# Reordering the side work of a selective-scan stage beside its 128 states

**Profiler page.** One profiled execution on the slowest core, in us unless ns is written; L12 is line 12 of the kernel. 1 busy time (PEld: TensorE's weight loads), 2 busy tenths in 40 slices (PEclk: granted clock), 3 DMA queues, 4 the chain that ended last, 5 costly groups with the idle time before them and its releaser, 6 DMA issues. The chain is left out here.

```text
span 2679.7 us, 34770 instructions
## 1 busy us (share of the span) xinstructions
PE 2355.8 (88%) x12026; PEld 1741.7 (65%) x12026; DVE 1859.1 (69%) x3478; ACT 1423.0 (53%) x3017; POOL 989.3 (37%) x785
## 2 busy tenths in 40 slices
PE   6677677699799999999979999688898887899998
PEld 3455566588698999999967777233333333677776
DVE  5646555777666666666567776488888887777776
ACT  6221222399444445445355555565555554778787
POOL 4000000021222222222215556588888886222222
PEclk8668898899899999999989999799888998999999
DMA  4000000000000000000011222222232221011112
GB/s 181 0 1 0 1 1 0 1 1 1 17 1 1 1 1 1 1 1 1 1 64 45 61 63 63 63 83 80 77 84 83 79 82 39 14 44 48 44 48 59
DMA packets 47551, 96.46 MB, mean 36 GB/s; under 512 B 5120, under 2 KB 9232, under 8 KB 46864
## 3 DMA queue, kind: packets, MB, share of 16 engines
q1 hardware_dynamic: 47344, 94.22, 11.6%
q0 software_dynamic: 32, 0.02, 0.0%
HBM read 91.34 MB, written 2.88 MB: 35 GB/s over the span
## 5 line engine op out<-in xcount | busy, mean ns | idle before, releaser
L194 PE MATMUL ps<-TMPr 128*128 128x512 f32 (+4 forms) x3840 | 956.9, 401 | 72.9 <-DVE TMPr L210 34.7
L194 PEld LDWEIGHTS ps<-TMPr 128*128 128x128 f32 (+3 forms) x3840 | 719.3, 191 | 327.4 <-issue 118.8
L214 POOL TENSOR_TENSOR TMP<-TMP 128x512 f32<-128x512 f32 (+2 forms) x496 | 631.8, 1298 | 670.6 <-ACT TMP L205 464.3
L194 PE MATMUL ps<-TMP 128*128 128x65 f32 (+5 forms) x4352 | 518.3, 287 | 1.2 <-DVE TMP L209 0.5
L194 PEld LDWEIGHTS ps<-TMP 128*128 128x128 f32 (+3 forms) x4352 | 473.6, 191 | 54.4 <-issue 25.9
L194 PE MATMUL ps<-TMP,W 128*128 128x512 f32 (+5 forms) x720 | 379.3, 651 | 86.4 <-POOL TMP L214 36.1
L205 ACT ACTIVATE TMP<-ps,W 128x256 f32<-128x256 f32 (+2 forms) x528 | 283.2, 583 | 312.4 <-DVE TMP L210 184.2
L210 DVE TENSOR_TENSOR TMP<-ps,TMP 128x512 f32<-128x512 f32 (+1 forms) x434 | 252.5, 603 | 110.7 <-PE ps L194 60.2
L194 PEld LDWEIGHTS ps<-TMP,W 128*128 128x128 f32 (+3 forms) x720 | 130.1, 199 | 257.7 <-issue 144.8
L205 ACT ACTIVATE TMPr<-ps,W 128x512 fp32r<-128x512 f32 x352 | 242.6, 689 | 102.5 <-PE ps L194 83.0
L214 POOL TENSOR_TENSOR XT<-XT,XK 128x512 f32<-128x512 f32 x128 | 175.9, 1374 | 292.7 <-DVE XK L213 274.5
(11 more groups left out here) (188 smaller groups left out, 2618.8 us busy)
## 6 DMA issues: line engine op xcount, KB each, us to landing
TMP<-rows SPq DMA_DIRECT2D x168, 256.0 KB, 3.6
TMP<-gates SPq DMA_DIRECT2D x112, 256.0 KB, 3.3
W<-wp SPq DMA_DIRECT2D x1, 4124.0 KB, 13.2
W<-wp SPq DMA_DIRECT2D x1, 3072.0 KB, 25.0
W<-wp SPq DMA_DIRECT2D x1, 2136.5 KB, 18.2
XT<-xT SPq DMA_DIRECT2D x4, 512.0 KB, 5.4
out<-XK SPq DMA_DIRECT2D x8, 256.0 KB, 2.4
W<-wp SPq DMA_DIRECT2D x1, 1993.0 KB, 13.6
```

The costliest lines, as they stand in the source:

```text
L194: return nc.tensor.matmul(out, lhsT, rhs, start=start, stop=stop, **k)
L214: gtt = lambda o, a, b, op: nc.gpsimd.tensor_tensor(o, a, b, op)
```

**Starting point.**

| | before |
|---|---|
| time, median of 3 | 2685.3 us (2669.96 to 2694.73) |
| profiled execution: time, span | 2681.56 us, 2679.7 us |
| busy in the whole span: TensorE (PE), VectorE (DVE), ScalarE (ACT), GpSimd (POOL) | 2355.8, 1859.1, 1423.0, 989.3 us |
| mean granted TensorE clock | 0.93 |
| first scan of the stage, first half of the last chunk's gated output | 1714.21 us, 2253.72 us |

**Reference program.**

```
skip  = silu(skip_w @ norm(x))
u     = silu(causal_conv4(in_w @ norm(x)))
delta = softplus(wd2 @ (wd1 @ u))
B, C  = wb @ u, wc @ u                        # 16 rows each
h_n   = exp(-exp(A_n) * delta) * h_n(t-1) + delta * u * B_n      for n = 0..15
y     = sum_n C_n * h_n + W_D * u
out   = out_w @ (y * skip) + 2 * x, then a LayerNorm and the next layer's router logits
```

**Change tried.** The preparation of the next chunk and the norms get fixed states of their own in a table. ScalarE's read of a skip product ("open_out"), of the logits ("logits_out"), and the log of the softplus become steps of their own. The output product moves from bank 7 to the norms' bank, one state later. In each state the list now has the sums, then the own steps of that state (the other way round where the sum is of a GpSimd product), and then the C row; before, the C row stood ahead of the own steps. The low part of B and C reads the raw copy in SBUF, not the PSUM bank, and SyncE's store of the rows comes with the first head of its chunk, not with the copy. The loop runs nine states longer for the last chunk's output and norm.

```diff
@@ -2251,23 +2251,25 @@
         reads = [g for g in range(GN) if not by_pool(g)]
 
         def prepare(i):
-            yield [("open", (i, 0))]
-            yield [("gate", (i, 0)), ("conv", (i, 0))]
-            yield [("conv_out", (i, 0))]
-            yield [("shut", (i, 0)), ("open", (i, 1))]
-            yield [("gate", (i, 1)), ("conv", (i, 1))]
-            yield [("conv_out", (i, 1))]
-            yield [("shut", (i, 1)), ("rank", i)]
-            yield [("rank_out", i), ("bc", i)]
-            yield [("delta", (i, 0)), ("bc_out", i), ("bc_low", i)]
-            yield [("softplus", (i, 0)), ("delta", (i, 1))]
-            yield [("softplus", (i, 1))]
-            yield [("explog", i)]
-            yield [("dx", i)]
+
+            return {2: [("open", (i, 0)), ("open_out", (i, 0)), ("gate", (i, 0))],
+                    3: [("conv", (i, 0))],
+                    4: [("conv_out", (i, 0)), ("open", (i, 1)), ("shut", (i, 0))],
+                    5: [("open_out", (i, 1)), ("gate", (i, 1))],
+                    6: [("conv", (i, 1))],
+                    7: [("conv_out", (i, 1)), ("shut", (i, 1))],
+                    8: [("rank", i), ("rank_out", i)],
+                    9: [("bc", i), ("bc_out", i)],
+                    10: [("delta", (i, 0)), ("softplus", (i, 0)), ("bc_low", i)],
+                    11: [("delta", (i, 1)), ("softplus", (i, 1)), ("exp", i)],
+                    12: [("log", i)],
+                    13: [("dx", i)]}
 
         NORM = {6: ("centre", "square", "root", "norm", "back", "rows", "back2", "rows2"),
-                7: ("centre", "square", "root", "norm", "back", "rows", "logits")}
+                7: ("centre", "square", "root", "norm", "back", "rows", "logits", "logits_out")}
         norm = lambda n, i: [(s, (n, i)) for s in NORM[n]]
+
+        NORM_AT = {6: (10, 12, 13, 14, 15, 15, 15, 16), 7: (3, 4, 5, 6, 7, 8, 9, 9)}
 
 
         turning = {i: ((i + 1) % NCH, (i + 2) % NCH) for i in range(NCH)}
@@ -2277,37 +2279,38 @@
         both = lambda s: [(s, (0, 0)), (s, (0, 1))]
         plan = norm(6, 0) + [("weights", 8)] + both("conv") + both("conv_out") + both("shut") + norm(6, 1)[:3]
         plan += [("rank", 0), ("bc", 0), ("rank_out", 0), ("bc_out", 0)] + both("delta")
-        plan += [("softplus", (0, 0)), ("bc_low", 0), ("softplus", (0, 1)), ("explog", 0), ("dx", 0)]
-        beside = {-1: [("open", (0, 0))] + norm(6, 1)[3:4], 0: [("gate", (0, 0)), ("open", (0, 1))] + norm(6, 1)[4:],
-                  1: [("gate", (0, 1))]}
-        nxt = None
-        for g in range(-2, GN + 1):
+        plan += [("softplus", (0, 0)), ("bc_low", 0), ("softplus", (0, 1)), ("exp", 0), ("log", 0), ("dx", 0)]
+        beside = {-1: [("open", (0, 0)), ("open_out", (0, 0))] + norm(6, 1)[3:4],
+                  0: [("gate", (0, 0)), ("open", (0, 1)), ("open_out", (0, 1))] + norm(6, 1)[4:], 1: [("gate", (0, 1))]}
+        for i in range(NCH - 1):
+            for j, steps in prepare(i + 1).items():
+                beside.setdefault(16 * i + j, []).extend(steps)
+        for i in range(NCH):
+            late = 16 * (i + 1)
+            if i >= 2:
+                for step, j in zip(NORM[6], NORM_AT[6]):
+                    beside.setdefault(16 * (i - 2) + j, []).append((step, (6, i)))
+            beside.setdefault(late + 1, []).insert(0, ("out", i))
+            beside.setdefault(late + 2, []).append(("result", i))
+            for step, j in zip(NORM[7], NORM_AT[7]):
+                beside.setdefault(late + j, []).append((step, (7, i)))
+        for g in range(-2, GN + 10):
             if g + 2 < GN:
                 plan.append(("head", g + 2))
             if 0 <= g + 1 < GN:
                 plan.append(("decay", g + 1))
             if 0 <= g < GN:
                 plan.append(("body", g))
-            if 16 <= g and g % 16 == 1:
-                plan.append(("result", g // 16 - 1))
+            sums = []
             if 0 <= g - 1 < GN:
-                plan.append(("tail", g - 1))
+                sums.append(("tail", g - 1))
                 if (g - 1) % 16 == 15:
-                    plan.append(("output", (g - 1) // 16))
+                    sums.append(("output", (g - 1) // 16))
+
+            own = beside.get(g, [])
+            plan += own + sums if g >= 1 and by_pool(g - 1) else sums + own
             if 0 <= g + 1 < GN:
                 plan.append(("read", g + 1))
-            plan += beside.get(g, [])
-            if g >= 0 and g % 16 == 1 and g // 16 + 1 < NCH:
-                nxt = prepare(g // 16 + 1)
-            if nxt is not None and g % 16 != 0:
-                plan += next(nxt, [])
-            i, j = divmod(g, 16)
-            if 1 <= i < NCH and 2 <= j < 9:
-                plan.append(norm(7, i - 1)[j - 2])
-            if g >= 0 and i + 2 < NCH and j >= 9:
-                plan += norm(6, i + 2)[j - 9:j - 8] if j < 15 else norm(6, i + 2)[6:8]
-        plan.append(("result", NCH - 1))
-        plan += norm(7, NCH - 1)
 
         oe = of(plan, "open")
         const = Sig(sem("s7_constants"), ("bias", "select", "A", "diagonals"))
@@ -2335,15 +2338,22 @@
         taps = Sig(sem("s7_taps"), ("taps",))
 
 
-        norms_in_turn = of(plan, "centre")
-        norm_let_go = {a: norms_in_turn[j - 1] if j else None for j, a in enumerate(norms_in_turn)}
+        norms_in_turn = picked(plan, "centre", "out")
+        in_front = {t: norms_in_turn[j - 1] if j else None for j, t in enumerate(norms_in_turn)}
+
+        def norms_bank_free(e, s, a):
+            last = in_front[s, a]
+            if last is not None and last[0] == "out":
+                e.wait_ge(*res_dve.at(last[1]))
+            elif last is not None:
+                e.wait_ge(*(n_xk if last[1][0] == 6 else n_lgs).at(last[1]))
 
 
         takers = []
         for s, a in plan:
             if s == "open":
                 takers.append(("skip", a))
-            elif s in ("conv", "rank", "bc", "delta", "output"):
+            elif s in ("conv", "rank", "bc", "delta"):
                 takers.append((s, a))
         first_bank = {("conv", (0, 0)): 7, ("conv", (0, 1)): 5, ("rank", 0): 6, ("bc", 0): 4, ("delta", (0, 0)): 7, ("delta", (0, 1)): 5,}
         bank_no = lambda s, a: first_bank.get((s, a), 7)
...
@@ -2453,11 +2461,11 @@
                         if n == 0:
                             mm(Yp[x], tile(WDd, x), ch(sets[i % 2][1], x), True, False)
                         mm(Yp[x], w("ident"), Cb[(2 * a + x) % 4], False, n == 15).then_inc(*y_pe((a, x)))
-                elif step == "output":
-                    bank_free(e, step, a)
+                elif step == "out":
+                    norms_bank_free(e, step, a)
                     e.wait_ge(*zg_dve.at((a, 1)))
                     for x in range(2):
-                        r = mm(bank(step, a), tile(w("outT"), x), ch(sets[a % 2][2], x), x == 0, x == 1)
+                        r = mm(pn, tile(w("outT"), x), ch(sets[a % 2][2], x), x == 0, x == 1)
                     r.then_inc(*out_pe(a))
 
         def carry(e, g, x):
...
@@ -2537,6 +2546,7 @@
                     acopy(BCs[a % 2][0:32, :], bank("bc", a)[0:32, :])
                     if a >= 2:
                         e.wait_ge(s_row[a % 2], 16 * (a // 2))
+                        e.wait_ge(*bc_dve.at(a - 2))
                     acopy(Bw[a % 2], bank("bc", a)[0:32, :]).then_inc(*raw_act(a))
                 elif step == "decay":
                     i, n = divmod(a, 16)
...
@@ -2574,9 +2584,9 @@
                     e.wait_ge(*ev_act.at(a))
                     stt(xs, xs, 1.0, ch(ev, x), ALU.add, ALU.mult).then_inc(*xs_dve(a))
                 elif step == "bc_low":
-                    BC, p = BCs[a % 2], bank("bc", a)
+                    BC = BCs[a % 2]
                     e.wait_ge(*raw_act.at(a))
-                    minus(BC[32:64, :], p[0:32, :], BC[0:32, :]).then_inc(*bc_dve(a))
+                    minus(BC[32:64, :], Bw[a % 2], BC[0:32, :]).then_inc(*bc_dve(a))
                 elif step == "dx":
                     dl = sets[a % 2][2]
                     e.wait_ge(*ln_act.at(a))
...
@@ -2661,11 +2671,11 @@
             e.wait_ge(*me_w.at((6, 7, "low")))
             nc.sync.dma_start(Wtap, vecs_d[2:3, :].partition_broadcast(128)).then_inc(s_conv, 16)
             for step, a in plan:
-                if step == "bc_out":
-                    e.wait_ge(*raw_act.at(a))
-                    nc.sync.dma_start(rows_d[a], Bw[a % 2]).then_inc(s_row[a % 2], 16)
-                elif step == "head":
+                if step == "head":
                     i, n = divmod(a, 16)
+                    if n == 0:
+                        e.wait_ge(*raw_act.at(i))
+                        nc.sync.dma_start(rows_d[i], Bw[i % 2]).then_inc(s_row[i % 2], 16)
                     e.wait_ge(s_row[i % 2], 16 * (i // 2 + 1))
                     if a >= 4:
                         e.wait_ge(*u_pool.at((a - 4, 1)))
```

(17 more changed lines are left out.)

**Effect.** New time over old: 0.9959, so close to no change.

Over 20 runs each, the kernel before took 2679.32 us (2669.96 to 2694.73) and the kernel after 2669.89 us (2659.05 to 2679.13). The ratio is 0.9959, 95% interval 0.9945 to 0.9973: 0.4% faster, about 11 us (9.4 us by the two medians), a third of the 32 us that were forecast. The span of the profiled execution fell from 2679.7 to 2664.2 us.

A forecast was written before the change was run, and what follows sets the result against it. No single engine was taken to bound the recurrence; waits from the order of work did. VectorE's 4.0 + 1.5 = 5.5 us a chunk, taken as 4, over 8 chunks gave 2685 - 32 = 2653 us, range 2632 to 2680.

The forecast's parts named there:

- SyncE stops for ScalarE's copy and that GpSimd then stands for its rows: Mid-chunk before the change: SyncE waits for the copy of the next chunk's B and C rows, and GpSimd stands 8.52 us.
- GpSimd's 8.5 us hide behind VectorE's: In each chunk: GpSimd's 8.5 us wait for broadcast rows overlaps VectorE's waits of 4.0 and 3.0 us.
- VectorE's path gives back 4.0 us a chunk for the low part: VectorE's low part of B and C: its wait for ScalarE's copy, 15.8 us in four chunks, goes a state later.
- The scans' wait for ScalarE falls by half: VectorE's scans: waits of 3.0 us a chunk shrink by about half through splitting exp from log and spreading norms, giving 1.5.
- Own products ahead of the C row: TensorE's order in a state: these cost some waits, so with TensorE's 61.0 us load 5.5 us a chunk becomes 4.
- the way to a loss: Products ahead of the C row: VectorE waits 1.5 us in five states a chunk, 60 us lost, 2713 us; no separate chance.
- 4 us a chunk over 8 chunks: Whole scan stage: every one of 8 chunks gains 4 us, 32 us in all, from 2685 to 2653 us.

**Why the prediction was wrong.**

The main cause of the measured outcome: two small parts of the change, taken alone, give at least its whole gain, and the reordering that the change is mostly made of costs time. The first part is that SyncE's store of the B and C rows moves to the next chunk's first head, the second that the low part of B and C is taken a state later, from SBUF. With these two and nothing else changed, the kernel took 0.9934 of before [0.9905, 0.9962]; with the whole change 0.9959 [0.9945, 0.9973]; with the whole change but without these two parts 1.011 [1.0077, 1.0144]. So the reordering alone is a loss clear of noise. What it costs on top of the two parts is seen in the length of the scan stage (first scan to last gated output, one profile each): 540.4 us before, 514.0 with the two parts, 526.0 with the whole change, 568.4 with the reordering alone.

Where VectorE's time went, in us between 1850 and 2150 us (below: "in 300"), read from one profile each:

| | before | the two parts alone | the change | the change, gate and shut later |
|---|---|---|---|---|
| waits ahead of the low part | 15.8 | 0.1 | 0.3 | 4.7 |
| waits of the scans for ScalarE's decays | 13.0 | 23.1 | 6.5 | 6.6 |
| waits ahead of the products with the C row | 18.3 | 8.7 | 14.9 | 17.7 |
| waits for ScalarE ahead of gate and shut | 1.7 | 1.7 | 17.9 | 5.9 |
| shut itself, busy | 6.3 | 7.0 | 12.2 | 10.7 |

Gate is VectorE's product that ends the silu of the skip path, shut the one that ends the silu of a convolution.

**What the store cost before.** The prediction said that SyncE stops for ScalarE's copy and that GpSimd then stands for its rows. That holds. SyncE's timeline of the kernel before, around the stop (start us, length, then engine, line and operands):

```profile
1942.28 3.70 SPq L2677 DMA_DIRECT2D TMP<-rows  x2
1962.71 0.32 SPq L2666 DMA_DIRECT2D rows<-TMP  x1
1963.08 0.42 SPq L2677 DMA_DIRECT2D TMP<-rows  x1
```

From 1945.98 (1942.28 + 3.70) to 1962.71 us no row was asked for; the next broadcast went out behind the store, and GpSimd, which had used up its rows at 1958.3, stood until 1966.56. The profile puts this wait of 8.22 us down to TensorE, but a row lands a median of 3.6 us behind its issue here, which from 1963.08 us leads to 1966.7; and with the store moved alone GpSimd's longest wait for TensorE was 2.5 us. The Trainium skill, page "DMA: Bandwidth & Descriptors", section "Anatomy of one DMA — SWDGE (gpsimd) path", says that a semaphore wait is taken by the issuing sequencer before dispatch. This trace, on SyncE's queue, agrees: a load that had nothing to do with the store went out behind it, 16.7 us after the load before. Not all of that was the store's, as loads also wait for a free buffer; with the store moved alone the gap at this place was 5.1 us (1945.11 to 1950.22).

**A step that failed: "GpSimd's 8.5 us hide behind VectorE's".** The prediction counted GpSimd's wait for its rows as worth nothing. With the store moved alone the kernel took 0.9945 of before and the stage became 14.1 us shorter, although VectorE's wait of 4.1 us a chunk for the low part stayed (15.9 us in 300, before 15.8). The wait did not reach VectorE through the scans, which stood only 1.0 us in 300 for GpSimd. It came through TensorE, which stood for GpSimd's products and so was late with the C row. TensorE's wait for GpSimd and VectorE's products with the C row, 1850 to 2150 us, first in the kernel before, then with the store moved alone:

```profile
PE ps L194 <- POOL TMP L214: 16.4, 6, 4.2
L210 DVE TENSOR_TENSOR TMP<-ps,TMP 128x512 f32<-128x512 f32 x95 | 60.5, 678 | 18.6 <-PE ps L194 10.2 <-DVE TMP L2598 7.1 <-issue 1.0
```

```profile
PE ps L194 <- POOL TMP L214: 2.3, 3, 1.5
L210 DVE TENSOR_TENSOR TMP<-ps,TMP 128x512 f32<-128x512 f32 x98 | 62.1, 675 | 9.8 <-PE ps L194 5.3 <-DVE TMP L2598 4.4
```

VectorE's waits ahead of these products halved, from 18.6 to 9.8 us; the table above has them as the sum of the named ones, 18.3 in the kernel before. This error alone would have made the forecast too small. The steps below made it too large.

**Right in kind, too large in size: VectorE's path gives back 4.0 us a chunk for the low part.** Moving the low part on top of the store made the stage a further 12.3 us shorter, 1.5 a chunk, as the scans' wait for ScalarE's decays rose to 23.1 us in 300. In the times these 12.3 us are not clear of noise.

**The scans' wait for ScalarE falls by half: right in number, but no gain.** It went from 13.0 to 6.5 us in 300 with the whole change. Against the two parts alone the reordering cut it from 23.1 to 6.5, and the waits ahead of gate and shut rose from 1.7 to 17.9: the time was spent again.

**Own products ahead of the C row: about the size that was taken off.** The prediction took 1.5 us a chunk off for them and for TensorE's load (5.5 down to 4) and named them as the way to a loss. VectorE's waits ahead of the products with the C row are 14.9 us in 300 with the change and 8.7 with the two parts alone, so 6.2 more, or 1.4 a chunk (66 us of 300). That looks smaller beside the kernel before (18.3) only because the store's wait was in that number. That the order causes it was not isolated. Putting the C row first again took the wait away but made the stage 49 us longer.

**The step that failed most: new waits within a state were put at nothing.** The new table puts ScalarE's copy of a convolution and VectorE's shut that uses it into one state (4 and 7), and in just these states the product with the C row is GpSimd's, so VectorE comes to shut right behind its scans. ScalarE, in list order, first owes the decay of the next state. That decay waits for a buffer that this state's scan lets go. ScalarE's timeline of the kernel after in such a state:

```profile
1998.41 0.19 ACT L208 COPY SM<-TMP 128x1 f32<-128x1 f32 x1 [1.53 <-DVE TMP L2608]
1998.50 0.69 ACT L205 ACTIVATE ps<-TMP,SM 128x512 f32<-128x512 f32 x1
1999.52 0.19 ACT L208 COPY SM<-TMP 128x1 f32<-128x1 f32 x1 [0.33 <-DVE TMP L2608]
1999.62 0.69 ACT L205 ACTIVATE ps<-TMP,SM 128x512 f32<-128x512 f32 x1
2000.24 1.24 ACT L205 ACTIVATE TMP<-ps,SM 128x512 f32<-128x512 f32 x2
```

and VectorE's beside it:

```profile
1997.16 2.33 DVE L2608 TENSOR_TENSOR_SCAN TMP<-ps,TMP 128x512 f32<-128x512 f32 x2
2001.52 1.25 DVE L213 SCALAR_TENSOR_TENSOR TMP<-TMP 128x512 f32<-128x512 f32 x1 [2.03 <-ACT TMP L205]
```

The scans end at 1999.49; carry, decay and copy follow one another on ScalarE to 2001.48; shut starts at 2001.52, 2.03 us late. In all, VectorE's waits for ScalarE ahead of gate and shut were 17.9 us in 300, or 4 us a chunk, where the kernel before had 1.7, for there shut came a state behind its copy. With gate and shut moved between the scans of the next state and nothing else changed, 5.9 us were left and the stage fell from 526.0 to 516.9 us. That is 9 of the 12 us by which the whole change is behind the two parts alone. It rests on one profile of each kernel; the times (0.9929 and 0.9959 of before) have overlapping intervals. The other 3 us were not isolated; shut itself is still longer there, 10.7 us in 300 against 7.0 with the two parts alone.

**The sum: "4 us a chunk over 8 chunks".** In chunks 1 to 5 the gain was 3.35 us each, close to 4. That is luck: GpSimd's wait was worth more than forecast, the low part less, and the waits ahead of gate and shut took off what the forecast had not priced. The factor 8 was wrong. Chunk 0 had a wait of only 1.3 us for the low part, kept it (1.2), and got 4.2 us more of waits ahead of gate and shut (0.9 before, 5.1 after); the last chunk prepares no successor and has neither of the repaired waits; chunk 6 gained 0.3 us, though it has both waits, and why is open. Five times 3.35 less 2.4 is 14.3 us of the stage, and the timed gain was about 11. The starting point of the forecast, 2685 us, was the median of three runs; over 20 runs the kernel before takes 2679.32 us, so the forecast of 2653 us was also 6 us off by its start.

**GpSimd as the new limit** was tested as a rival. With about 6.5 us of its work a chunk left out (half of its products with the C row) the kernel took 1.0002 of before, not less than the 0.9959 of the change, and GpSimd waited 46.8 us in 300 for the scans. No gain from a lighter GpSimd was seen, though why the kernel became slower stays open.

**What to carry to other kernels.**

When several engines follow one list in order, putting a producer's and a consumer's step into the same slot exposes whatever the producer still owes ahead of it, most of all where the consumer has little else to do in that slot. An engine that issues both loads and stores should meet a store's wait only when the data are long ready, as every prefetch behind it stops too. A wait that seems hidden behind another engine's is worth a run of its own, and a gain per round is multiplied by the rounds that have the wait, not by all.

**What the runs showed of the hardware.**

The same VectorE instruction had very different lengths. Shut multiplies two SBUF tensors of 128x512. By form, 1850 to 2150 us, first in the kernel before, then after (count, busy us, mean ns, idle before):

```profile
L213 DVE SCALAR_TENSOR_TENSOR TMP<-TMP 128x512 f32<-128x512 f32 x9 | 6.3, 695 | 0.0
```

```profile
L213 DVE SCALAR_TENSOR_TENSOR TMP<-TMP 128x512 f32<-128x512 f32 x10 | 12.2, 1215 | 15.6 <-ACT TMP L205 15.6
```

Its sister gate, which reads one operand from PSUM, stayed at 683 and 686 ns. Between 1840 and 2000 us shut took 0.66 to 0.88 us in five kernels where VectorE had stood 0.2 us or less ahead of it, and 1.06 to 1.82 us where VectorE had stood 0.77 us or more; but in chunk 0 of the kernel before it took 1.51 and 1.08 us without any wait. The Trainium skill, page "SBUF — State Buffer", section "Who interferes with whom", says that a VectorE instruction with two SBUF inputs contends with a GpSimd instruction that reads SBUF, that the shared port pair is an exclusive lock, and that the order of issue decides who blocks. The lengthening fits that, GpSimd's products being 1.32 us long here; but in the kernel before GpSimd was 85% busy as well, and no run isolates why most of its shuts escaped. In the kernel after it is worth about 1.0 us a chunk (two shuts, 0.52 us longer each).

The low part of B and C fits too. With an input from PSUM it took 680 ns in the three kernels that have it so; with both from SBUF its mean was 708 to 1394 ns in the other five. Again the kernel before, then the one with half of GpSimd's products left out:

```profile
L210 DVE TENSOR_TENSOR TMPr<-ps,TMPr 32x512 fp32r<-32x512 f32 x4 | 2.7, 680 | 15.8 <-ACT TMP L208 15.8
```

```profile
L210 DVE TENSOR_TENSOR TMPr<-TMP,TMPr 32x512 fp32r<-32x512 f32 x4 | 3.9, 968 | 1.5 <-ACT TMP L208 1.4
```
